# Masking three of eight expert blocks on the vector engines in place of a gate product on TensorE

## The chip, the core and the metric

The kernel runs on one core of a Trainium2 chip. Its engines run side by side, each through its own queue in order: TensorE (PE, matrix products; its weight loads are shown as PEld), VectorE (DVE), ScalarE (ACT), GpSimd (POOL), and SyncE (SP), which here only starts transfers. They wait for each other by semaphores. The metric is the time of one execution on the device in microseconds.

## What is computed

The input is x, 8 sequences of 256 tokens with 128 numbers each. The output is x plus two terms of the normalized x: an attention without a softmax, with a decaying causal mask, and a mixture of 32 experts, each token going to one of them.

```
xn  = layernorm(x)
q, k, v = split(xn @ W_qkv.T + b_qkv)
M   = where(i >= j, 0.99 ** (i - j), 0)
att = ((q @ k.T) / sqrt(128) * M) @ v
...
e   = argmax(xn @ router_w.T + router_b)           # one of 32 experts for each token
h   = relu(xn @ weights1[e] + bias1[e])            # 32 hidden units
ffn = relu(h @ weights2[e] + bias2[e])
out = x + att + ffn
```

## The kernel before

The 2048 tokens are worked on in four groups of 512 (g = 0 to 3). Activations lie transposed: features on the 128 partitions, tokens along the columns. Each number is kept as a high part, rounded to the matrix format, and a low part, the rest; a product of two such matrices is three products on TensorE (high by high, high by low, low by high).

The experts are computed densely and the wrong ones are set to zero. The 32 experts of 32 hidden units make 1024 hidden rows, in eight blocks of 128 rows (four experts each). For block b of a group, `hidden(g, b)` makes three products of w1 and x into one of three PSUM buffers `ps_hid`. `hidden_gate(g, b)` (L552) adds a fourth product: `gate` (biases of the experts, with +2^120 or -2^120 as the upper limit) by `route`, the one-hot choice of each token in three copies. It adds the bias for a token's own expert and a huge negative number for all others, so that a ReLU leaves zero there. Then ScalarE writes the high part `hid_hi` = relu(ps_hid) (L295), VectorE the low part `hid_lo` = max(ps_hid, 0) - hid_hi (L375), and `output(g, b)` or, in the last group, `last_output(b)` makes three products of w2 with them into `ps_y`, over all eight blocks. A buffer of `ps_hid` is free for the third block after it once `hid_lo` is written.

Around this run, for the same and the next group (n = g + 1): on VectorE the statistics of the normalization (`norm_stats`), on GpSimd the reciprocal root `rstd` (`norm_scale`, L243), on VectorE the normalized x (`norm_apply`, four pieces, L394), on TensorE the transposes (L598), on ScalarE the evacuation of x and its high part (`evacuate_x`), on VectorE its low part (`split_x`). `row_products` gives the values and the router's logits. VectorE finds the maximum, compares, ranks and writes the one-hot (`rank_top`: `top`, `is_top`, `rank`, `top_rank`, `onehot`); TensorE transposes it (`spread_route`, L615) and ScalarE evacuates it as `route`. Keys, scores and attention are products of split matrices too; the low halves `keyT_lo`, `sc_lo` and `v_lo` are made on GpSimd (L254, L260, L248).

The order on each engine is written out by hand, one program for each engine, with a loop over the groups; what an engine does not find ready holds up all that is behind it. `ps_xk` is one PSUM buffer that the transposes, the route and the keys use in turn.

## Time and profile before

| what | us |
|---|---|
| median of 3 runs | 95.29 (94.72 to 95.41) |
| the profiled execution | 94.97 |
| its span, from the first instruction to the last | 93.20 |
| TensorE busy in the span | 84.6 |
| VectorE, ScalarE, GpSimd busy | 57.9, 37.0, 20.4 |

The span is what the trace covers; 1.77 us of the execution lie around it. Busy times of TensorE count from an instruction's start to a modelled end, and neighbours overlap. The clock that TensorE was granted is 0.996 of full speed.

### The profile page before, as it was taken

To read this page: it belongs to the slowest core of one execution; us is meant where nothing else is said; L and a number is where in the kernel's file an instruction comes from. 1 tells how busy PE (TensorE), PEld (TensorE's weight loads), DVE (VectorE), ACT (ScalarE), POOL (GpSimd) and SP (SyncE) were. 2 spreads that over 40 slices of the span, in tenths; PEclk is the share of its full clock that TensorE was granted. 3 is DMA by queue.
4 is the path that set the end of the run, shared out by engine and by line. 5 is a ranking of instruction groups with operands and counts; after the bars stand their busy time and mean duration, and the time that the engine had idled before them with its cause. 6 is when DMAs were issued, how large, how long until landed. Compare 5 with 4: busy or idle time off the path is not lost.

```text
span 93.2 us, 1296 instructions
## 1 busy us (share of the span) xinstructions
PE 84.6 (91%) x437; PEld 65.3 (70%) x437; DVE 57.9 (62%) x155; ACT 37.0 (40%) x73; POOL 20.4 (22%) x27
## 2 busy tenths in 40 slices
PE   5958899669799999999999999999999998999960
PEld 5936696336678796766787967667878676878950
DVE  0065539794969995719689957187897174283530
ACT  0515630984074207452642074526520745243100
POOL 4017060485005001260050002610500023005000
PEclk9999999999999999999999999999999999999998
DMA  1999950000000000020000000200000002000003
GB/s 22 199 305 414 441 222 0 0 0 0 4 0 7 0 0 0 0 113 0 0 4 7 0 0 0 113 0 0 0 0 7 0 0 113 0 0 0 0 0 113
DMA packets 2181, 4.85 MB, mean 52 GB/s; under 512 B 256, under 2 KB 1136, under 8 KB 2048
## 3 DMA queue, kind: packets, MB, share of 16 engines
q1 hardware_dynamic: 1728, 4.42, 12.8%
q10 hardware_dynamic: 400, 0.28, 1.1%
q0 software_dynamic: 48, 0.08, 0.6%
q8 instruction: 3, 0.05, 0.2%
q14 instruction: 2, 0.02, 0.1%
HBM read 3.73 MB, written 1.05 MB: 51 GB/s over the span
## 4 chain that ended last, share of the span: by engine, by line
PE 76%; DVE 10%; DMA 5%; issue 2%; ACT 2%; POOL 1%; DVEq 1%
PE ps_hid L552 7%; PE ps_hid L544 7%; PE ps_hid L546 6%; PE ps_hid L545 6%; PE ps_y L564 6%; PE ps_y L566 5%; PE ps_y L563 5%; DMA x<-in_x 5%; PE ps_xk L598 5%; PE ps_a L606 3%; PE ps_b L606 3%; DVE hid_lo L375 2%; PE ps_b L639 2%; PE ps_att L652 2%; DVE stats L380 2%
## 5 line engine op out<-in xcount | busy, mean ns | idle before, releaser
L375 DVE SCALAR_TENSOR_TENSOR hid_lo<-ps_hid,hid_hi 128x512 fp32r<-128x512 f32 x32 | 21.7, 689 | 12.6 <-ACT hid_hi L295 12.3
L295 ACT ACTIVATE hid_hi<-ps_hid 128x512 fp32r<-128x512 f32 x32 | 19.0, 598 | 22.1 <-PE ps_hid L552 22.1
L544 PE MATMUL ps_hid<-xT_hi,w_hi 128*128 128x512 f32 x32 | 13.7, 430 | 0.9 <-DVE w_lo L496 0.9
L563 PE MATMUL ps_y<-hid_hi,w_hi 128*128 128x512 f32 x24 | 12.8, 535 | 0.0
L545 PE MATMUL ps_hid<-xT_lo,w_hi 128*128 128x512 f32 x32 | 12.7, 398 | 0.0
L546 PE MATMUL ps_hid<-xT_hi,w_lo 128*128 128x512 f32 x32 | 12.6, 394 | 0.0
L552 PE MATMUL ps_hid<-route,gate 96*128 96x512 bf16 x32 | 11.6, 389 | 0.8 <-DVE gate L490 0.8
L260 POOL TENSOR_TENSOR sc_lo<-sc,sc_hi 128x512 fp32r<-128x512 f32 x4 | 5.1, 1276 | 20.8 <-ACT sc_hi L323 20.8
L564 PE MATMUL ps_y<-hid_hi,w_lo 128*128 128x512 f32 x24 | 9.5, 395 | 0.0
L566 PE MATMUL ps_y<-hid_lo,w_hi 128*128 128x512 f32 x24 | 9.5, 394 | 0.0
L394 DVE TENSOR_SCALAR xn<-x,mv,rstd 128x128 f32<-128x128 f32 x16 | 4.8, 360 | 6.7 <-POOL rstd L243 6.7
L552 PEld LDWEIGHTS ps_hid<-route,gate 96*128 96x128 bf16 x32 | 2.8, 97 | 8.4 <-issue 6.3
L248 POOL TENSOR_TENSOR v_lo<-v,v_hi 128x256 fp32r<-128x256 f32 x4 | 3.5, 864 | 21.9 <-ACT v_hi L306 21.9
L544 PEld LDWEIGHTS ps_hid<-xT_hi,w_hi 128*128 128x128 f32 x32 | 6.2, 193 | 2.2 <-issue 1.3
L318 ACT ACTIVATE route<-ps_xk 96x512 bf16<-96x512 f32 x4 | 2.4, 592 | 12.5 <-PE ps_xk L615 12.5
L546 PEld LDWEIGHTS ps_hid<-xT_hi,w_lo 128*128 128x128 f32 x32 | 6.1, 192 | 1.5
L380 DVE BATCH_NORM_STATS2 stats<-x 128x6 f32<-128x128 f32 x16 | 3.5, 279 | 5.5 <-DMA x<-in_x 5.5
L545 PEld LDWEIGHTS ps_hid<-xT_lo,w_hi 128*128 128x128 f32 x32 | 6.2, 194 | 0.9
L658 PE MATMUL ps_hid<-ones 128*128 128x128 f32 x22 | 5.6, 435 | 1.0 <-POOL ones L237 1.0
L300 ACT ACTIVATE xT<-ps_xk 128x512 f32<-128x512 f32 x4 | 2.4, 598 | 8.5 <-PE ps_b L639 7.7
L658 PEld LDWEIGHTS ps_hid<-ones 128*128 128x128 f32 x22 | 5.1, 334 | 1.0 <-POOL ones L237 1.0
L563 PEld LDWEIGHTS ps_y<-hid_hi,w_hi 128*128 128x128 f32 x24 | 4.7, 195 | 0.8
(119 smaller groups left out, 162.8 us busy)
## 6 DMA issues: line engine op xcount, KB each, us to landing
w<-in_w SPq DMA_DIRECT2D x2, 512.0 KB, 7.4
x_byT<-in_xT SPq DMA_DIRECT2D x1, 1024.0 KB, 10.8
x<-in_x SPq DMA_DIRECT2D x1, 768.0 KB, 9.1
outT_d<-outT SPq DMA_DIRECT2D x3, 256.0 KB, 2.5
x<-in_x SPq DMA_DIRECT2D x1, 256.0 KB, 4.8
outT_d<-outT SPq DMA_DIRECT2D x2, 128.0 KB, 2.1
wattn<-in_wattn ACTq DMA_DIRECT2D x1, 129.0 KB, 4.9
const<-in_const SPq DMA_DIRECT2D x1, 128.0 KB, 7.7
```

Of the source, the lines that this page charges most:

```text
L295: act.activation(hid_hi[:, b, :], ps_hid[k % RP][:], ACT.Relu).then_inc(hid_hi_ready, 1)
L375: dve.scalar_tensor_tensor(hid_lo[:, b, :], ps_hid[k % RP][:], 0.0, hid_hi[:, b, :].bitcast(F32), ALU.max, ALU.subtract).then_inc(hid_lo_r ...
L380: part = dve.bn_stats(stats[:, t, :], x[:, n * GT + t * P:n * GT + (t + 1) * P])
L544: pe.matmul(acc, w1_hi[:, w], cols(xT_hi, g), start=True, stop=False)
L545: pe.matmul(acc, w1_hi[:, w], cols(xT_lo, g), start=False, stop=False)
L546: pe.matmul(acc, w1_lo[:, w], cols(xT_hi, g), start=False, stop=False)
L552: pe.matmul(ps_hid[k % RP][:], gate[:, b * EB:(b + 1) * EB, :].rearrange("p e h -> p (e h)"), cols(route, g), start=False, stop=True).then ...
L563: pe.matmul(ps_y[:], w2_hi[:, w], hid_hi[:, b, :], start=False, stop=False)
L564: pe.matmul(ps_y[:], w2_lo[:, w], hid_hi[:, b, :], start=False, stop=False)
L566: pe.matmul(ps_y[:], w2_hi[:, w], hid_lo[:, b, :], start=False, stop=b == NB - 1).then_inc(hid_used, 1)
L606: part = pe.matmul(bank[:, (t % 2) * SEQ:(t % 2) * SEQ + VW], xT[:, t, :], row_w[:], start=True, stop=True)
L658: pe.matmul(ps_hid[0][:, 0:P], ones[:], ones[:], start=True, stop=True)
```

## The change

Blocks 2, 4 and 5 of each group (`APART`) get no gate product. ScalarE evacuates them with the ReLU and a bias column (`hidden_apart`, into `hid`), which frees the PSUM buffer. A new product (`spread_index`) spreads each token's expert index over all partitions, ScalarE evacuates it (`index`, in `ps_xk`'s turn between the route and the keys). VectorE compares the index with each row's own expert and multiplies (`mask`, into `routed`), ScalarE writes the high part (`hidden_hi_apart`), GpSimd the low part (`hidden_lo_apart`). `hid` and `routed` have two buffers each.

The order changes too: on GpSimd the reciprocal root goes ahead of the keys' split; on VectorE the low part of block 6 goes behind the ranking, and that of the next group's block 0 ahead of the attention's sum; on TensorE the attention products go behind the gates of the next group. The waits of the products ask for `hid_ready` or `apart_lo_ready` where the block is one of the three.

GpSimd's program in group 0, from the split of the values (`v_lo`) to that of the next group's values; first before:

```order
L248 TENSOR_TENSOR v_lo<-v,v_hi 128x256
L254 TENSOR_TENSOR keyT_lo<-keyT,keyT_hi 128x256
L243 TENSOR_TENSOR rstd<-var_eps,minus_half 128x4
L260 TENSOR_TENSOR sc_lo<-sc,sc_hi 128x512
L248 TENSOR_TENSOR v_lo<-v,v_hi 128x256
```

The same place of GpSimd's program with the change (L276 is the root, L287 the keys, L293 the scores):

```order
L281 TENSOR_TENSOR v_lo<-v,v_hi 128x256
L276 TENSOR_TENSOR rstd<-var_eps,minus_half 128x4
L287 TENSOR_TENSOR keyT_lo<-keyT,keyT_hi 128x256
L271 TENSOR_TENSOR hid_lo<-routed,hid_hi 128x512 x2
L293 TENSOR_TENSOR sc_lo<-sc,sc_hi 128x512
L271 TENSOR_TENSOR hid_lo<-routed,hid_hi 128x512
L281 TENSOR_TENSOR v_lo<-v,v_hi 128x256
```

The root stands ahead of the keys; the splits of blocks 2 and 4 stand ahead of the scores', that of block 5 behind it.

VectorE's program in group 0, from the masked scores (`sc`) to the ranking and the next low part; first before:

```order
L449 SCALAR_TENSOR_TENSOR sc<-ps_b,route_rows,const 128x128 x2
L375 SCALAR_TENSOR_TENSOR hid_lo<-ps_hid,hid_hi 128x512
L400 TENSOR_TENSOR xT_lo<-ps_xk,xT_hi 128x512
L375 SCALAR_TENSOR_TENSOR hid_lo<-ps_hid,hid_hi 128x512
L406 TENSOR_TENSOR route_rows<-ps_a,row_b 128x66
L406 TENSOR_TENSOR route_rows<-ps_b,row_b 128x66
L424 TENSOR_REDUCE top<-route_rows 128x4
L426 TENSOR_TENSOR is_top<-route_rows,top 128x128
L429 TENSOR_TENSOR rank<-is_top,const 128x128
L433 TENSOR_REDUCE top_rank<-rank 128x4
L436 TENSOR_TENSOR onehot<-rank,top_rank 128x384
L375 SCALAR_TENSOR_TENSOR hid_lo<-ps_hid,hid_hi 128x512
```

The same place of VectorE's program with the change:

```order
L519 SCALAR_TENSOR_TENSOR sc<-ps_b,route_rows,const 128x128 x2
L445 SCALAR_TENSOR_TENSOR routed<-index,const,hid 128x512
L470 TENSOR_TENSOR xT_lo<-ps_xk,xT_hi 128x512
L476 TENSOR_TENSOR route_rows<-ps_a,row_b 128x66
L476 TENSOR_TENSOR route_rows<-ps_b,row_b 128x66
L494 TENSOR_REDUCE top<-route_rows 128x4
L496 TENSOR_TENSOR is_top<-route_rows,top 128x128
L499 TENSOR_TENSOR rank<-is_top,const 128x128
L503 TENSOR_REDUCE top_rank<-rank 128x4
L506 TENSOR_TENSOR onehot<-rank,top_rank 128x384
L437 SCALAR_TENSOR_TENSOR hid_lo<-ps_hid,hid_hi 128x512 x2
```

The mask of block 5 stands where its low part was, and the low part of block 6 went from ahead of the routing rows to behind the one-hot.

```diff
+APART = (2, 4, 5)
...
+    c[:, C_EXPERT:C_RANK] = E - (EB * np.arange(NB)[None, :] + np.arange(P)[:, None] // H)
+    c[:, C_RANK] = E - np.arange(P) % E
...
+        b1_col = sb("b1_col", [P, NB])
+        spread = sb("spread", [E, P], BF16)
...
+        index = sb("index", [P, TOK], BF16)
+        hid = sb("hid", [P, 2, GT])
+        routed = sb("routed", [P, 2, GT])
...
+            def hidden_lo_apart(g, b):
+                k = g * NB + b
+                m = apart(k)
+                wait(pool, apart_hi_ready, m + 1)
+                wait(pool, hid_used, k + 1 - RH)
+                pool.tensor_tensor(hid_lo[:, b, :], routed[:, m % 2, :], hid_hi[:, b, :].bitcast(F32),
+                                   ALU.subtract).then_inc(apart_lo_ready, 1)
...
+                if g < last:
+                    norm_scale(g + 1)
                 split_keys(g)
-                if g < last:
-                    norm_scale(g + 1)
+                hidden_lo_apart(g, 2)
+                hidden_lo_apart(g, 4)
                 split_scores(g)
+                hidden_lo_apart(g, 5)
...
+            def hidden_apart(g, b):
+                k = g * NB + b
+                m = apart(k)
+                wait(act, apart_mm, m + 1)
+                wait(act, routed_ready, m - 1)
+                act.activation(hid[:, m % 2, :], ps_hid[k % RP][:], ACT.Relu,
+                               bias=b1_col[:, b:b + 1]).then_inc(hid_ready, 1)
+            def hidden_hi_apart(g, b):
+                k = g * NB + b
+                m = apart(k)
+                wait(act, routed_ready, m + 1)
+                wait(act, hid_used, k + 1 - RH)
+                act.activation(hid_hi[:, b, :], routed[:, m % 2, :], ACT.Copy).then_inc(apart_hi_ready, 1)
...
+            def evacuate_index(n):
+                wait(act, index_mm, n + 1)
+                act.activation(cols(index, n), ps_xk[:], ACT.Copy).then_inc(index_ready, 1)
...
+            act.wait_ge(b1_in, 16)
             for g in range(NG):
                 n = g + 1
                 if g == 0:
+                    evacuate_index(g)
                     hidden_hi(g, 1)
-                    hidden_hi(g, 2)
+                    hidden_apart(g, 2)
                 evacuate_keys(g)
                 hidden_hi(g, 3)
-                hidden_hi(g, 4)
+                hidden_hi_apart(g, 2)
+                hidden_apart(g, 4)
                 if g < last:
                     evacuate_x(n)
-                hidden_hi(g, 5)
+                hidden_hi_apart(g, 4)
                 scores_hi(g)
+                hidden_apart(g, 5)
+                hidden_hi_apart(g, 5)
                 hidden_hi(g, 6)
                 hidden_hi(g, 7)
                 if g < last:
                     evacuate_route(n)
                     hidden_hi(n, 0)
+                    evacuate_index(n)
+                    hidden_hi(n, 1)
                     value_hi(n)
-                    hidden_hi(n, 1)
-                    hidden_hi(n, 2)
+                    hidden_apart(n, 2)
...
+            def mask(g, b):
+                m = apart(g * NB + b)
+                wait(dve, index_ready, g + 1)
+                wait(dve, hid_ready, m + 1)
+                wait(dve, apart_lo_ready, m - 1)
+                dve.scalar_tensor_tensor(routed[:, m % 2, :], cols(index, g), const[:, C_EXPERT + b:C_EXPERT + b + 1],
+                                         hid[:, m % 2, :], ALU.is_equal, ALU.mult).then_inc(routed_ready, 1)
...
+            dve.tensor_copy(spread[:], const[0:E, C_RANK:C_MASK].broadcast_to([E, P])).then_inc(spread_ready, 1)
...
-                hidden_lo(g, 4)
+                mask(g, 4)
                 mask_scores(g)
-                hidden_lo(g, 5)
+                mask(g, 5)
                 if g < last:
                     split_x(n)
-                hidden_lo(g, 6)
                 if g < last:
                     evacuate_route_rows(n)
                     rank_top(n)
+                hidden_lo(g, 6)
                 hidden_lo(g, 7)
                 if g < last:
                     evacuate_values(n)
                     if n < last:
                         norm_stats(n + 1)
+                if g < last:
+                    hidden_lo(n, 0)
                 add_attention(g)
                 if g < last:
-                    hidden_lo(n, 0)
                     hidden_lo(n, 1)
                     combine(g)
-                    hidden_lo(n, 2)
+                    mask(n, 2)
...
+                done = b in APART
+                if k >= RP and (b - RP) % NB in APART:
+                    wait(pe, hid_ready, apart(k + 1 - RP))
+                else:
+                    wait(pe, hid_lo_ready, together(k + 1 - RP))
                 wait(pe, xT_lo_ready, g + 1)
                 pe.matmul(acc, w1_hi[:, w], cols(xT_hi, g), start=True, stop=False)
                 pe.matmul(acc, w1_hi[:, w], cols(xT_lo, g), start=False, stop=False)
-                pe.matmul(acc, w1_lo[:, w], cols(xT_hi, g), start=False, stop=False)
+                product = pe.matmul(acc, w1_lo[:, w], cols(xT_hi, g), start=False, stop=done)
+                if done:
+                    product.then_inc(apart_mm, 1)
...
+            def spread_index(n):
+                wait(pe, spread_ready, 1)
+                wait(pe, route_ready, n + 1)
+                pe.matmul(ps_xk[:], spread[:], route[0:E, n * GT:(n + 1) * GT], start=True, stop=True).then_inc(index_mm, 1)
             def key_products(n):
-                wait(pe, route_ready, n + 1)
+                wait(pe, index_ready, n + 1)
...
+            spread_index(0)
+            for b in (0, 1):
...
-                hidden_gate(g, 4)
                 write_y(g, 1)
                 if g < last:
                     transpose_x(n)
                 score_products(g)
                 hidden(g, 5)
-                hidden_gate(g, 5)
                 write_y(g, 2)
                 hidden(g, 6)
                 hidden_gate(g, 6)
@@ -710,18 +805,18 @@
                 write_y(g, 4)
                 if g < last:
                     hidden(n, 0)
-                attention_products(g)
                 write_y(g, 5)
                 if g < last:
                     spread_route(n)
                     hidden(n, 1)
                     hidden_gate(n, 0)
                     hidden_gate(n, 1)
+                    spread_index(n)
+                attention_products(g)
                 write_y(g, 6)
                 write_y(g, 7)
                 if g < last:
                     hidden(n, 2)
-                    hidden_gate(n, 2)
```

## Rows read from the trace of the kernel before

**Rows 1.** Page, part 4: the chain that ended last, by engine.

```profile
PE 76%; DVE 10%; DMA 5%; issue 2%; ACT 2%; POOL 1%; DVEq 1%
```

**Rows 2.** Groups by line: count, busy us, mean ns, idle us before.

```profile
L552 PE MATMUL ps_hid<-route,gate 96*128 96x512 bf16 x32 | 11.6, 389 | 0.8 <-DVE gate L490 0.8
...
L260 POOL TENSOR_TENSOR sc_lo<-sc,sc_hi 128x512 fp32r<-128x512 f32 x4 | 5.1, 1276 | 20.8 <-ACT sc_hi L323 20.8
...
L394 DVE TENSOR_SCALAR xn<-x,mv,rstd 128x128 f32<-128x128 f32 x16 | 4.8, 360 | 6.7 <-POOL rstd L243 6.7
...
L312 ACT ACTIVATE keyT<-ps_xk,u_col 128x512 f32<-128x512 f32 x4 | 2.8, 691 | 0.3
```

**Rows 3.** Timeline, block 4 of group 1: start us, us.

```profile
41.60 0.39 PE L552 MATMUL ps_hid<-route,gate 96*128 96x512 bf16 x1
...
42.30 0.39 PE L566 MATMUL ps_y<-hid_lo,w_hi 128*128 128x512 f32 x1
...
42.62 1.01 PE L598 MATMUL ps_xk<-const,xn 128*128 128x128 f32 x4
```

**Rows 4.** Timeline of the start, and durations of L248 (min/median/max).

```profile
8.57 0.63 DVE L394 TENSOR_SCALAR xn<-x,mv,rstd 128x128 f32<-128x128 f32 x1
...
8.64 0.48 POOL L268 TENSOR_TENSOR bias_rest<-bias_rest,bias_parts 32x160 f32<-32x160 f32 x1 [0.36 <-ACT bias_parts L335]
...
18.83 0.68 DVE L496 TENSOR_TENSOR w_lo<-w,w_hi 128x512 fp32r<-128x512 f32 x1
...
18.87 1.24 POOL L248 TENSOR_TENSOR v_lo<-v,v_hi 128x256 fp32r<-128x256 f32 x1
...
L248 POOL TENSOR_TENSOR v_lo<-v,v_hi x4: 739/739/1239, 18.9 to 74.4; 128x256 fp32r<-128x256 f32 x4
```

**Rows 5.** Timeline from the first gate products to the first score products.

```profile
17.18 0.81 PE L552 MATMUL ps_hid<-route,gate 96*128 96x512 bf16 x3 [0.78 <-DVE gate L490]
...
18.09 0.41 ACT L306 ACTIVATE v_hi<-v 128x256 fp32r<-128x256 f32 x1
...
22.19 1.01 POOL L243 TENSOR_TENSOR rstd<-var_eps,minus_half 128x4 f32<-128x4 f32 x1 [0.97 <-DVE var_eps L388]
...
23.41 1.12 DVE L394 TENSOR_SCALAR xn<-x,mv,rstd 128x128 f32<-128x128 f32 x4 [1.30 <-POOL rstd L243]
...
24.79 0.36 PE L635 MATMUL ps_a<-xT_hi,keyT_hi 128*128 128x256 f32 x1
```

**Rows 6.** Timeline of group 1 from block 5 on.

```profile
44.65 0.48 PE L544 MATMUL ps_hid<-xT_hi,w_hi 128*128 128x512 f32 x1
...
46.44 0.64 ACT L323 ACTIVATE sc_hi<-sc 128x512 fp32r<-128x512 f32 x1
...
48.72 0.22 DVE L406 TENSOR_TENSOR route_rows<-ps_a,row_b 128x66 f32<-128x66 f32 x1
...
50.40 0.56 DVE L436 TENSOR_TENSOR onehot<-rank,top_rank 128x384 bf16<-128x384 f32 x1
...
51.40 0.28 PE L649 MATMUL ps_att<-sc_hi,v_hi 128*128 128x256 f32 x1
...
52.46 0.48 PE L563 MATMUL ps_y<-hid_hi,w_hi 128*128 128x512 f32 x1
...
53.24 0.39 PE L615 MATMUL ps_xk<-ident_bf,onehot 128*96 128x128 bf16 x4
...
54.31 0.60 PE L552 MATMUL ps_hid<-route,gate 96*128 96x512 bf16 x2
```

**Rows 7.** Timeline of the last group from block 5 on.

```profile
81.51 0.48 PE L544 MATMUL ps_hid<-xT_hi,w_hi 128*128 128x512 f32 x1
...
83.23 0.63 ACT L323 ACTIVATE sc_hi<-sc 128x512 fp32r<-128x512 f32 x1
...
83.94 1.29 POOL L260 TENSOR_TENSOR sc_lo<-sc,sc_hi 128x512 fp32r<-128x512 f32 x1 [5.38 <-ACT sc_hi L323]
...
86.54 0.28 PE L649 MATMUL ps_att<-sc_hi,v_hi 128*128 128x256 f32 x1
```

More of the change, by code:

```diff
@@ L83, in wait, with apart, together, build @@
         eng.wait_ge(sem, value)
-def build(nc, x_d, xT_d, wattn_d, wvr_d, bvr_d, w1_d, w2_d, b_d, const_d, out_d):
+def apart(k):
+    return k // NB * len(APART) + sum(b < k % NB for b in APART)
+def together(k):
+    return k - apart(k)
+def build(nc, x_d, xT_d, wattn_d, wvr_d, bvr_d, w1_d, w2_d, b_d, b1_d, const_d, out_d):
     with ExitStack() as ctx:
@@ L577, in last_output @@
                         pe.matmul(last_y(h), bias_parts[:, 0:D], half(route, h), start=True, stop=False)
-                wait(pe, hid_hi_ready, k + 1)
+                if b in APART:
+                    wait(pe, apart_hi_ready, apart(k + 1))
+                else:
+                    wait(pe, hid_hi_ready, together(k + 1))
                 if b < NB - 1:
@@ L583, in last_output @@
                         pe.matmul(last_y(h), w2_lo[:, w], hid_hi[:, b, piece], start=False, stop=False)
[L584 removed]
+                if b in APART:
+                    wait(pe, apart_lo_ready, apart(k + 1))
+                else:
+                    wait(pe, hid_lo_ready, together(k + 1))
                 for h, piece in enumerate(pieces):
@@ L680, in _ @@
             pe.wait_ge(gate_ready, 1)
-            for b in range(LEAD):
+            spread_index(0)
+            for b in (0, 1):
                 hidden_gate(0, b)
```

36 lines of the change are left out of this document (24 added, 12 removed).

## The prediction

> **What bounds the kernel now.** I read the chain that ended last first: TensorE holds three quarters of it [rows 1]. Then the groups by line, for what one of each operation takes [rows 2]. Then the timeline of a group of 512 tokens. Its products follow one another without a gap: from the gate product of block 4 at 41.60 us to the third product after it, at 42.30, are three steps of 0.233 us [rows 3]. That step, and not the 389 ns of a gate product's row, is what one product costs, because matmuls overlap. The only small gap of this stretch stands ahead of the transposes: the product that starts at 42.30 should free TensorE at 42.53, and they start at 42.62. So TensorE is the bound. A product taken off is worth 0.23 us, as long as no other engine becomes late. VectorE, ScalarE and GpSimd have slack, but the change draws on it everywhere.
>
> **Products taken off.** Each group loses three gate products (blocks 2, 4, 5) and gains one that spreads the expert index: 2 x 0.23 = 0.46 us. The reciprocal root, moved ahead of the keys' split, ends VectorE's wait for it (6.7 us in four waits [rows 2]); TensorE gains 0.09 us by that, at the transposes of groups 1 and 2. If that were all, the change would be worth about 4 x 0.46 = 1.9 us and a little more.
>
> **What is added, and its cover.** The masks on VectorE have two inputs in SBUF; the nearest row with two such inputs and 512 columns takes 0.68 us [rows 4], the same as the operation that they replace. ScalarE's evacuation with a bias column is priced at 0.69 us, as the keys' [rows 2], and its second copy at 0.64, as the scores' [rows 6]. GpSimd's three splits a group cost 1.28 us each [rows 2]. The index evacuation costs no more than that. All of it fits in the engines' idle time: GpSimd's work in a group, now one split of 1.28, two of 0.74 [rows 4] and a root of 1.0 [rows 5], doubles to 7.6 us, beside 60 full products (14 us) and the smaller ones on TensorE. What matters is who waits for whom. The small DMA of the bias columns and the cast of the rank column cost nothing: both fall into waits of their engines in the first 8 us, and the data is wanted ten microseconds later. If the cast falls into the first reciprocal root, it may cost 0.1.
>
> **The port.** Two places of the trace show VectorE and GpSimd in each other's way [rows 4]. GpSimd's split of the first values starts at 18.87 us, beside VectorE's w_lo (two SBUF inputs, until 19.51), and takes 1239 ns where the other three take 739: it stood 0.5 us, nearly all the overlap. And VectorE's second xn at 8.57 takes 0.63 us where the mean of all is 0.36 [rows 2]: GpSimd's subtraction at 8.64 went first, and xn ended 0.08 us after it. So one excludes the other for a whole instruction, and a GpSimd operation that waits gets in between two of VectorE. Operations with one PSUM input, such as hid_lo, do not suffer. What no row shows is a VectorE operation with two SBUF inputs held up by GpSimd. Its cost lies between nothing and the rest of a split, up to 1.28 us. I take the exclusion to work both ways, since the rows show it in one direction for each kind. The Trainium skill ("SBUF — State Buffer", Who interferes with whom) says the same: an instruction of VectorE with two SBUF inputs and a GpSimd instruction that reads SBUF exclude each other, and whichever issues second blocks fully. By that rule the sum is the one below; by the two shown directions alone it would be the second rival.
>
> This speaks against the change. The masks, the comparison with the maximum, the rank and the one-hot all have two SBUF inputs, xn is of the kind that was held up, and GpSimd gets twelve operations of 1.28 us more.
>
> **The start (estimate +2.1 us).** [rows 5] The index product pushes the first gate product from 17.18 to 17.41, so ScalarE's value copy ends at 18.73. GpSimd's value split still starts at 18.87, but VectorE's w_lo comes only at 19.06: now w_lo stands, until 19.61, and ends at 20.15 instead of 19.51. The work behind it is late by 0.65: the statistics of group 1, and the reciprocal root, 22.84 to 23.85 instead of 22.19 to 23.20. Here the new order on GpSimd hurts. The root stands at the head of its queue and waits for VectorE, and behind it the keys' split (0.74, as the values'; ready at about 21.2) and block 2's split (1.28, ready at about 22.5) pile up. They come out just when VectorE wants to write xn. Between the pieces of xn GpSimd gets in twice: keys to 24.55, first piece of xn, split to 25.85, then three pieces of some 0.25. The last ends at about 26.6 (before: 23.41 + 1.12 = 24.53). The score products follow the last piece by 0.26 us; they start at about 26.85 instead of 24.79. TensorE has nothing else there: from w_lo's end at 20.15 it has 14 products that need no transposes, 3.3 us, and runs out at about 23.5. The two gate products saved ahead of this point are lost in the same wait.
>
> **The middle of a group (estimate +0.68 us, three times).** [rows 6] I count from the first product of block 5 (44.65 in group 1). GpSimd splits block 4 from 2.02 to 3.30, because ScalarE's copy for it stands behind the evacuation of the next x. ScalarE copies the scores from about 1.85 (before: 46.44, so 1.79) and then evacuates block 5 until 3.08. The mask of block 5 is thus due at 3.11, stands until 3.30, and ends at 3.85. The split of the scores then takes GpSimd to about 5.05. VectorE does the split of x and begins the routing rows at 4.39; undisturbed, the one-hot would end 2.24 us later (48.72 to 50.96), at 6.63. But at 5.10, when the comparison with the maximum is due, block 5's split, ready since 4.6, has just taken the port, until 6.3. The one-hot ends some 1.1 us late, at 7.70.
> TensorE wants the one-hot at: before 53.24, so 8.59; less one gate product and the attention products (51.40 to 52.46, 1.06 us), which now stand behind: 7.30. It waits until 7.8. Block 1 of the next group then needs the low half of block 6, which now stands behind the ranking on VectorE: it ends at 8.30, and block 1's three products run from 8.35 to 9.05. Undisturbed, the gate products would start 1.07 us after the spread (54.31 - 53.24), at 8.37. So 0.68 us are lost. Without the port, one-hot and low half would be ready at 6.6 and 7.2 and nothing would stand. The rest of the group has room: the masks' outputs are due at TensorE 1 to 3 us after they are ready, and the index is evacuated 2 us ahead of the key products.
>
> **The end (estimate +0.85 us).** [rows 7] In the last group there are no transposes and no routing, so the chain through four engines is exposed. From block 5 at 81.51 the scores' copy runs 1.72 to 2.35, their split 2.43 to 3.72, and block 5's evacuation ends at 2.94. The mask stands until 3.72 and ends at 4.27; ScalarE's copy ends at 4.95, GpSimd's split at 6.3. TensorE is at block 5's output 5.03 (86.54) less one gate product = 4.80, and after two of three products, at 5.27, wants the low half. It waits 1.08 us, less 0.23 for the gate product. Without the port the wait is still 0.45.
>
> **Sum.** Start +2.1; groups 0 and 1: -0.46 - 0.09 + 0.68 = +0.13 each; group 2 to block 5 of the last: -0.46 + 0.68 = +0.22; the end +0.85. Together +3.4 us on the profiled execution's 94.97: 98.4 us. That execution lies 0.32 us under the median of the three runs (95.29), within their spread. About 1% is what a measurement of this kernel can tell from no change.
>
> **The rivals.**
> No exclusion for the new work (faster): the value split's 0.5 us and xn's 0.3 us were accidents of the start. Then the start costs 0.31 (index product and evacuation ahead of block 1 on ScalarE), the groups give 0.55, 0.55 and 0.46, and the end costs 0.45 - 0.23 = 0.22: 94.97 - 1.03 = 93.9. Against it stand both rows of the port; for it, that each is a single event. It decides if xn of group 1 is not held up.
> Only xn is held up: two-input operations go on beside GpSimd. The start costs 1.7 (keys and split between the pieces of xn, but no late w_lo), the rest as in the case above: 94.97 + 1.7 - 1.56 + 0.22 = 95.3, no change.
> GpSimd keeps the port from one instruction to the next: the scores' split goes ahead of block 5's mask, which then ends at 5.1 and not 3.85, and the one-hot at 8.55. Each of three groups loses 0.85 more: 98.4 + 2.55 = 101.0. The pair keys and root of before lies back to back on GpSimd, but VectorE wanted nothing there, so the trace doesn't decide.
>
> **How the numbers follow.** Exclusion both ways, 98.4: 0.55, with a range of its own of 97.6 to 99.2, as the order in which the port is granted moves each of the three stalls by some 0.2. No exclusion: 0.18. Only xn: 0.15. GpSimd keeps the port: 0.12. The range leaves out the last one and takes in the first three, 93.8 to 99.3. Faster by over 1% is most of the second case, 0.15; within 1% the rest of it and nearly all of the third, 0.18; slower 0.67.
>
> **What the profile after would show.** xn of group 1 held up, the last piece ending near 26.6, with GpSimd's keys and hid_lo between its pieces; in the later groups the comparison with the maximum (or the rank) lasting over 1 us; the spread of the route late, at 7.8 us after block 5; at the end TensorE waiting about 1 us for GpSimd's hid_lo. If these operations keep their 0.3 us, the first rival holds. I am wrong as well if a wait stands at the key products or at block 4's output, where I see room.

## The result, and the profile after

The changed kernel takes 99.47 us (99.35 to 99.68, four runs), the kernel before 95.27 us beside it (94.72 to 95.41): a ratio of 1.047, with an interval of 1.044 to 1.050. It is slower, as forecast, but 1.1 us above the forecast and 0.2 us above the range. The profiled execution took 99.68 us with a span of 97.6 us. Medians, ranges and ratios here and below leave out executions more than 1.5% above the fastest of their kernel, and no duration is read from the profiled execution of the kernel with the lengthened code (below), which ran at a granted clock of 0.60 and took 138.5 us.

To see where the 4.71 us against the profiled execution of before (94.97 us) went, I cut both executions at the same marks: the start of block 5's first product in each group, the end of the last output operation, the end of the span, the end of the run.

| stretch | before, us | after, us | difference | forecast |
|---|---|---|---|---|
| start to block 5 of group 0 | 25.93 | 27.74 | +1.81 | +2.1 |
| group 0 to 1 | 18.72 | 18.81 | +0.09 | +0.13 |
| group 1 to 2 | 18.72 | 18.81 | +0.09 | +0.13 |
| group 2 to 3 | 18.14 | 18.86 | +0.72 | +0.22 |
| block 5 of the last group to the last output operation | 8.96 | 9.94 | +0.98 | +0.85 |
| last output operation to the end of the span | 2.7 | 3.5 | +0.8 | 0 |
| run less span | 1.8 | 2.0 | +0.2 | 0 |

Four of the seven lines are within 0.3 us of the forecast. The step from group 2 to 3 is not, and the last two lines were in no sum at all. (They go by the trace's full span, 97.64 us; the expectations below have 3.4 and 2.1 us, 0.7 and 0.3 more than before, from the rounded 97.6.)

The groups by line, after (columns as in [rows 2]; L445 is the mask, L271 GpSimd's split of a masked block, L496 the comparison with the maximum):

```profile
L271 POOL TENSOR_TENSOR hid_lo<-routed,hid_hi 128x512 fp32r<-128x512 f32 x12 | 15.5, 1290 | 14.1 <-ACT hid_hi L347 14.1
...
L445 DVE SCALAR_TENSOR_TENSOR routed<-index,const,hid 128x512 f32<-128x512 bf16 x12 | 9.5, 790 | 10.3 <-issue 6.6 <-ACT hid L339 3.7
...
L630 PE MATMUL ps_hid<-route,gate 96*128 96x512 bf16 x20 | 7.4, 402 | 0.0
L464 DVE TENSOR_SCALAR xn<-x,mv,rstd 128x128 f32<-128x128 f32 x16 | 6.8, 487 | 2.1 <-POOL rstd L276 2.1
L293 POOL TENSOR_TENSOR sc_lo<-sc,sc_hi 128x512 fp32r<-128x512 f32 x4 | 6.7, 1665 | 0.4 <-ACT sc_hi L379 0.4
...
L496 DVE TENSOR_TENSOR is_top<-route_rows,top 128x128 f32<-128x128 f32 x4 | 4.3, 1070 | 0.1
```

Twelve gate products are gone (20, where [rows 2] has 32). xn has lost its wait for the root but each piece takes 487 ns and not 360, the scores' split 1665 and not 1276, the comparison 1070 as the mean of four, of which the one at the start took 293. VectorE and GpSimd stand in each other's way, in both directions.

The start, timeline of after (start us, us, engine, line), to set beside [rows 4, 5]:

```profile
18.76 0.73 POOL L281 TENSOR_TENSOR v_lo<-v,v_hi 128x256 fp32r<-128x256 f32 x1
19.02 1.02 DVE L567 TENSOR_TENSOR w_lo<-w,w_hi 128x512 fp32r<-128x512 f32 x1
...
19.31 0.47 PE L718 MATMUL ps_xk<-xT_hi,g_hi 128*128 128x512 f32 x1 [1.35 <-ACT index L374]
...
22.77 1.01 POOL L276 TENSOR_TENSOR rstd<-var_eps,minus_half 128x4 f32<-128x4 f32 x1 [3.29 <-DVE var_eps L458]
...
23.76 0.74 POOL L287 TENSOR_TENSOR keyT_lo<-keyT,keyT_hi 128x256 fp32r<-128x256 f32 x1
...
23.99 2.34 DVE L464 TENSOR_SCALAR xn<-x,mv,rstd 128x128 f32<-128x128 f32 x4 [1.30 <-POOL rstd L276]
...
24.45 1.28 POOL L271 TENSOR_TENSOR hid_lo<-routed,hid_hi 128x512 fp32r<-128x512 f32 x1
...
26.59 0.36 PE L731 MATMUL ps_a<-xT_hi,keyT_hi 128*128 128x256 f32 x1
```

The order of the value split and w_lo has turned: now w_lo stands (1.02 us where it took 0.68) and v_lo keeps its 0.73. Keys and block 2's split run between the pieces of xn, which take 2.34 us and not 1.12. The last piece ends at 26.33 and the score products start at 26.59, against 24.79 before. Ahead of that the key products stood 1.35 us for the index, which cost nothing of its own here: TensorE still runs out of work before xn is there.

The middle of group 1, timeline of after (block 5's first product at 46.55):

```profile
48.57 1.27 POOL L271 TENSOR_TENSOR hid_lo<-routed,hid_hi 128x512 fp32r<-128x512 f32 x1 [3.12 <-ACT hid_hi L347]
...
49.68 0.75 DVE L445 SCALAR_TENSOR_TENSOR routed<-index,const,hid 128x512 f32<-128x512 bf16 x1 [1.45 <-issue]
49.80 1.79 POOL L293 TENSOR_TENSOR sc_lo<-sc,sc_hi 128x512 fp32r<-128x512 f32 x1
...
51.54 1.30 POOL L271 TENSOR_TENSOR hid_lo<-routed,hid_hi 128x512 fp32r<-128x512 f32 x1
51.66 1.33 DVE L496 TENSOR_TENSOR is_top<-route_rows,top 128x128 f32<-128x128 f32 x1
...
53.67 0.56 DVE L506 TENSOR_TENSOR onehot<-rank,top_rank 128x384 bf16<-128x384 f32 x1
...
54.28 0.42 PE L705 MATMUL ps_xk<-ident_bf,onehot 128*96 128x128 bf16 x4 [0.34 <-DVE onehot L506]
...
54.88 0.50 PE L620 MATMUL ps_hid<-xT_hi,w_hi 128*128 128x512 f32 x1 [0.18 <-DVE hid_lo L437]
```

Read as a relay. GpSimd's split of block 4 holds block 5's mask until 49.84; the mask ends at 50.43 and has held the scores' split, which so takes 1.79 us; block 5's split follows at once and holds the comparison with the maximum for 1.33 us. The one-hot ends 7.68 us after block 5's first product, and TensorE waits for it and then for block 6's low half.

The end, timeline of after, beside [rows 7]:

```profile
86.64 1.30 POOL L293 TENSOR_TENSOR sc_lo<-sc,sc_hi 128x512 fp32r<-128x512 f32 x1 [0.42 <-ACT sc_hi L379]
...
87.23 1.25 DVE L445 SCALAR_TENSOR_TENSOR routed<-index,const,hid 128x512 f32<-128x512 bf16 x1 [1.33 <-issue]
...
89.23 1.28 POOL L271 TENSOR_TENSOR hid_lo<-routed,hid_hi 128x512 fp32r<-128x512 f32 x1 [1.29 <-ACT hid_hi L347]
...
90.56 0.38 PE L679 MATMUL ps_y<-hid_lo,w_hi 128*128 128x256 f32 x1 [0.62 <-POOL hid_lo L271]
```

The mask takes 1.25 us beside the scores' split, and TensorE stands until GpSimd's split ends at 90.51.

The close was the surprise. The DMA queues of after, in windows of 94 to 96, 96 to 98 and 97 to 100 us (q1 carries the stores, q14 instructions; packets, MB, share):

```profile
q1 hardware_dynamic: 279, 0.25, 37.9%
q14 instruction: 1, 0.01, 3.8%
...
q1 hardware_dynamic: 9, 0.01, 1.2%
...
q14 instruction: 1, 0.01, 1.1%
```

The last store, in two transfers, is 288 packets. An 8 KB packet of instructions is fetched in their midst, and nine of them come behind the rest, after 96.5 us, 0.8 us after the one before. A second one comes after the end of the span. Before has neither. The wait for the stores' landing, before and then after (line, us in total, times, longest):

```profile
SPq L87 <- DMA outT_d<-outT: 1.8, 1, 1.8
```

```profile
SPq L103 <- DMA outT_d<-outT: 2.6, 1, 2.6
```

### The profile page after: what moved, and what is told of

The parts are those of the page before. It is cut to its first block, busy times and chain, and to the rows that moved or that the text cites. A ratio compares the mean times of both kernels' runs of the same rounds, so it can differ in the third digit from the quotient of the medians.

```text
span 97.6 us, 1344 instructions
## 1 busy us (share of the span) xinstructions
PE 85.3 (87%) x429; PEld 65.4 (67%) x429; DVE 64.4 (66%) x156; ACT 46.5 (48%) x89; POOL 36.8 (38%) x39
## 4 chain that ended last, share of the span: by engine, by line
issue 38%; POOL 25%; DVE 12%; PE 11%; DMA 5%; ACT 3%; POOLq 2%; DVEq 0%; ACTq 0%
POOL hid_lo L271 12%; POOL sc_lo L293 6%; DMA x<-in_x 5%; POOL rstd L276 3%; POOL keyT_lo L287 2%; POOL v_lo L281 2%; PE ps_xk L688 2%; DVE xn L464 2%; DVE stats L450 2%; PE ps_a L696 1%; POOLq L103 1%; ACT xT L352 1%; DVE gate L561 1%; PE ps_hid L754 1%; PE ps_b L696 1%
## 5 line engine op out<-in xcount | busy, mean ns | idle before, releaser
L271 POOL TENSOR_TENSOR hid_lo<-routed,hid_hi 128x512 fp32r<-128x512 f32 x12 | 15.5, 1290 | 14.1 <-ACT hid_hi L347 14.1
L445 DVE SCALAR_TENSOR_TENSOR routed<-index,const,hid 128x512 f32<-128x512 bf16 x12 | 9.5, 790 | 10.3 <-issue 6.6
L437 DVE SCALAR_TENSOR_TENSOR hid_lo<-ps_hid,hid_hi 128x512 fp32r<-128x512 f32 x20 | 13.3, 683 | 3.4 <-ACT hid_hi L332 3.4
L332 ACT ACTIVATE hid_hi<-ps_hid 128x512 fp32r<-128x512 f32 x20 | 11.8, 594 | 4.4 <-PE ps_hid L630 4.4
L339 ACT ACTIVATE hid<-ps_hid,b_col 128x512 f32<-128x512 f32 x12 | 8.3, 688 | 9.3 <-PE ps_hid L622 9.3
L644 PE MATMUL ps_y<-hid_hi,w_hi 128*128 128x512 f32 x24 | 11.6, 483 | 0.0
L347 ACT ACTIVATE hid_hi<-routed 128x512 fp32r<-128x512 f32 x12 | 7.6, 633 | 4.9 <-DVE routed L445 4.9
L464 DVE TENSOR_SCALAR xn<-x,mv,rstd 128x128 f32<-128x128 f32 x16 | 6.8, 487 | 2.1 <-POOL rstd L276 2.1
L630 PE MATMUL ps_hid<-route,gate 96*128 96x512 bf16 x20 | 7.4, 402 | 0.0
L293 POOL TENSOR_TENSOR sc_lo<-sc,sc_hi 128x512 fp32r<-128x512 f32 x4 | 6.7, 1665 | 0.4 <-ACT sc_hi L379 0.4
```

The costliest lines, as they stand in the source:

```text
L271: pool.tensor_tensor(hid_lo[:, b, :], routed[:, m % 2, :], hid_hi[:, b, :].bitcast(F32), ALU.subtract).then_inc(apart_lo_ready, 1)
L293: pool.tensor_tensor(sc0_lo[:], sc0[:], sc0_hi[:].bitcast(F32), ALU.subtract).then_inc(sc_lo_ready, 1)
L332: act.activation(hid_hi[:, b, :], ps_hid[k % RP][:], ACT.Relu).then_inc(hid_hi_ready, 1)
L437: dve.scalar_tensor_tensor(hid_lo[:, b, :], ps_hid[k % RP][:], 0.0, hid_hi[:, b, :].bitcast(F32), ALU.max, ALU.subtract).then_inc(hid_lo_r ...
L445: dve.scalar_tensor_tensor(routed[:, m % 2, :], cols(index, g), const[:, C_EXPERT + b:C_EXPERT + b + 1], hid[:, m % 2, :], ALU.is_equal, A ...
L464: dve.tensor_scalar(xn[:, t, :], x[:, n * GT + t * P:n * GT + (t + 1) * P], mv[:, t, 0:1], rstd[:, t:t + 1], ALU.subtract, ALU.mult).then_ ...
```

## The experiments

Times are medians with the range; the kernel before beside them was between 95.21 and 95.46 us. Where I say "step", it is block 5 to block 5 of the next group.

**Gate products alone.** The kernel before without the gate products of blocks 2, 4 and 5; it leaves out these blocks' masks and bias.

```diff
+                done = b in (2, 4, 5) and k != 2
...
-                hidden_gate(g, 4)
...
-                hidden_gate(g, 5)
...
-                    hidden_gate(n, 2)
```

> The kernel before without the gate products of blocks 2, 4 and 5 (that of block 2 in group 0 stays), with nothing in their place: the masks and biases of these blocks are left out of the computation. If TensorE is the bound as the prediction said, 11 products of 0.233 us fall away, of which block 4's in group 0 stands ahead of the wait at the transposes: 10 x 0.233 = 2.3 us faster. If VectorE's wait for the reciprocal root paces the groups, less than 1 us.

Measured 93.27 us (93.07 to 93.72), ratio 0.980 (0.973 to 0.987), which is 1.9 us less and not the 2.3 that I expected. The first two steps are 18.26 and not 18.72, 0.46 us less for three products of 0.23. The one ahead of the transposes bought nothing, since the transposes still waited for xn: their row still lasts 1.01 us, and TensorE stands 0.31 us ahead of it and not 0.09. In the step to the last group, which has no transposes, all three count: 17.46 for 18.14. A product is worth what TensorE's rows say wherever nothing else is late.

**The root alone**, ahead of the keys' split in all groups, and in groups 1 and 2 only (the edit of the second):

```diff
+                if 0 < g < last:
+                    norm_scale(g + 1)
                 split_keys(g)
-                if g < last:
-                    norm_scale(g + 1)
+                if g == 0:
+                    norm_scale(1)
```

> The kernel before with only the reciprocal root ahead of the keys' split, in all groups. The trace after shows the four transposes of a later group in 0.35 us where the kernel before needs 0.89, because the pieces of xn paced them. By that, groups 1 and 2 give about 0.6 us each; at the start the keys' split comes between the pieces of xn and costs 0.5 to 0.7: together 0.5 to 0.7 us faster. By the prediction's figure (0.09 at each transposes) and the same cost at the start: 0.3 to 0.5 us slower.

> The kernel before with the reciprocal root ahead of the keys' split from group 1 on; group 0 keeps the old order. If the pieces of xn paced the transposes: about 1.2 us faster than before. By the prediction's figure: 0.2 us faster. If the port plays no part at the start, the same time as with the root ahead in all groups; if it does, 0.5 to 0.7 us less than that.

Measured 94.11 us (0.989, 0.982 to 0.996) in all groups and 93.95 us (0.988, 0.980 to 0.995) in the later ones. The first two steps are 18.10 and not 18.72, which is 0.62 us each, seven times my 0.09; the third, without transposes, stays at 18.15. The transposes of the second kernel, in its timeline:

```profile
60.78 0.60 PE L600 MATMUL ps_xk<-const,xn 128*128 128x128 f32 x4
61.13 0.37 PE L637 MATMUL ps_a<-xT_hi,keyT_hi 128*128 128x256 f32 x1
```

They last 0.35 us to the first score product; in before that was 0.89 us, behind the row of 1.01 us in [rows 3]. Four transposes in one row had hidden that each waited for its piece of xn. At the start the keys' split between the pieces of xn cost 0.2 us (10.33 us from VectorE's build of the gate table to block 5, against 10.11 where group 0 keeps its order), not the 0.5 to 0.7 that I expected. The second is the best version that computes everything, if not clearly ahead of the first: 1.2% under the kernel before, and 5.5 us under the changed one.

**The small additions alone** (bias columns' DMA, wider constants, cast, semaphores):

> The kernel before with the change's small additions alone: the DMA of the bias columns, nine more columns of constants, the cast of the rank column and eight more semaphores. In the changed kernel the stretch from the last output operation to the end of the span is 0.7 us longer and the time around the span 0.3 us longer. If these additions cause it, this kernel is 0.3 to 1.0 us slower than before; if not, the time is the same within 0.2 us.

Measured 95.39 us (94.91 to 96.04, ten runs), ratio 1.000 (0.996 to 1.004). They cost nothing, as forecast, and 2.6 us lie between the last output operation and the end of the span. They are not the close.

**GpSimd that only writes.** The twelve splits replaced by memsets of about their length; the blocks' low halves are left out.

```diff
-                pool.tensor_tensor(hid_lo[:, b, :], routed[:, m % 2, :], hid_hi[:, b, :].bitcast(F32),
-                                   ALU.subtract).then_inc(apart_lo_ready, 1)
+                for part in range(3):
+                    done = pool.memset(junk[:, 3 * m + part, :], 0.0)
+                done.then_inc(apart_lo_ready, 1)
...
```

> The changed kernel with GpSimd's three splits a group replaced by three memsets each into a spare buffer (some 1.3 us of work that reads nothing), at the same place of its queue and with the same waits; the low parts of blocks 2, 4 and 5 are left out, the products use the high part twice. Port theory (VectorE's two-input operations and GpSimd's reads exclude each other): the comparison with the maximum is back at 0.3 us in the later groups, and the step from block 5 to block 5 of the next group falls from 18.81 to about 18.0: 2.4 to 3.5 us faster than the changed kernel, 96 to 97. Queue theory (the long chain and the full GpSimd queue cost the time, the port only shows): within 0.5 us of the changed kernel.

Measured 97.68 us (97.52 to 98.89), 1.027 (1.018 to 1.036). Two places of its timeline, and the durations of xn (min/median/max):

```profile
24.42 2.53 DVE L466 TENSOR_SCALAR xn<-x,mv,rstd 128x128 f32<-128x128 f32 x4 [1.30 <-POOL rstd L278]
24.85 1.45 POOL L273 MEMSET junk<- 128x512 bf16 x3
...
51.32 1.45 POOL L273 MEMSET junk<- 128x512 bf16 x3
51.44 0.29 DVE L498 TENSOR_TENSOR is_top<-route_rows,top 128x128 f32<-128x128 f32 x1
...
L466 DVE TENSOR_SCALAR xn<-x,mv,rstd x16: 330/344/1960, 8.7 to 61.7; 128x128 f32<-128x128 f32 x16
```

The comparison with the maximum runs beside the memsets in 0.29 us, and steps fall to 17.98 us. xn is held by them all the same. So two kinds of hold are at work: the two-input operations of VectorE are held by what GpSimd reads, xn by memsets too. Its first piece took 1.96 us, from 24.42 to 26.38: it waited for the keys' split (until 24.91) and then for all three memsets (until 26.30). Here VectorE did not get in between two instructions of GpSimd, as the mask did at 49.84 in the changed kernel. The time is above my 96 to 97 because xn, and with it the start, stayed late: block 5 of group 0 comes at 28.36 us, against 27.74 in the changed kernel, 0.4 us of it with a later gate table.

**The ranking unblocked.** Block 5's split waits for the one-hot, and the attention products go back ahead of the spread:

```diff
+                if g < last:
+                    pool.wait_ge(onehot_ready, g + 2)
                 hidden_lo_apart(g, 5)
...
-                write_y(g, 5)
+                    attention_products(g)
...
                     spread_index(n)
-                attention_products(g)
+                    write_y(g, 5)
...
```

> The changed kernel with block 5's split on GpSimd waiting for the one-hot, and on TensorE the attention products back ahead of the route's spread, block 5's output behind the index product; the last group is unchanged. Port theory: the ranking runs undisturbed, and the steps from block 5 to block 5 fall from 18.81 to 18.0 or less: 2.4 us faster than the changed kernel, 97.1. Queue theory: block 5's split comes 1 us later and its output with it, so the time stays or rises.

Measured 97.82 us (97.00 to 98.31), 1.023 (1.013 to 1.034). The comparison, from that line's durations (min/median/max), keeps its 291 ns in every group; in the changed kernel the median of the four was 1326:

```profile
L498 DVE TENSOR_TENSOR is_top<-route_rows,top x4: 291/291/291, 14.8 to 69.3; 128x128 f32<-128x128 f32 x4
```

Steps are 17.95 us as expected, 0.86 less than the changed kernel's 18.81; this is what the two edits give together. The time is 0.7 us above what I expected; its first x arrived 5.2 us after its issue, against 4.6 in the changed kernel's profile, and this arrival moves whole runs (below).

**The index once.** The same kernel, with the index spread in group 0 only; the masks of the other groups use group 0's index.

```diff
-                    evacuate_index(n)
...
-                    spread_index(n)
...
-                wait(dve, index_ready, g + 1)
+                wait(dve, index_ready, 1)
...
```

> The kernel with the ranking unblocked (98.06 us, steps of 17.95 us from group to group), less the index product and its evacuation in groups 1 to 3, where the masks use group 0's index. It leaves out these groups' own indices, so the masks there are group 0's. Theory (the 0.31 us by which that step lies above the step with the root moved less three gate products, 18.10 - 0.46 = 17.64 us, is the index product of 0.23 us and its neighbours): steps of 17.65 to 17.72 us, a run of 97.1 to 97.4 us. Rival (the 0.31 us is a wait of the masked blocks somewhere else): steps of 17.9 us, 97.9 us.

Measured 95.97 us (95.76 to 96.46), 1.007 (1.003 to 1.010), steps of 17.43 us: 0.52 less for one product, more than I had put on it (steps of 17.65 to 17.72, 97.1 to 97.4 us). 17.43 is near the 18.10 of the root alone less three gate products (17.40). TensorE around the spread, first with the index, then without:

```profile
55.02 0.60 PE L632 MATMUL ps_hid<-route,gate 96*128 96x512 bf16 x2
55.56 0.39 PE L716 MATMUL ps_xk<-route,spread 32*128 32x512 bf16 x1
55.88 0.50 PE L646 MATMUL ps_y<-hid_hi,w_hi 128*128 128x512 f32 x1
56.21 0.40 PE L647 MATMUL ps_y<-hid_hi,w_lo 128*128 128x512 f32 x1
```

```profile
54.08 0.60 PE L631 MATMUL ps_hid<-route,gate 96*128 96x512 bf16 x2
54.33 0.58 PE L645 MATMUL ps_y<-hid_hi,w_hi 128*128 128x512 f32 x1
54.75 0.39 PE L646 MATMUL ps_y<-hid_hi,w_lo 128*128 128x512 f32 x1
```

From the gate products to the output's second product it is 1.19 us with the index product and 0.67 without. The product over 32 rows, between one over 96 and one over 128, costs 0.52 us and not the 0.23 of a product among its like. What in it costs this was not tested. The trace shows that the weight loads of the index product and of the one behind it begin only with their products (55.56 and 55.88), while without the index the output's load begins at 54.30, right behind the start of the last gate product.

**Two blocks masked** (2 and 4), block 5 by its gate product:

```diff
-APART = (2, 4, 5)
+APART = (2, 4)
...
```

> The changed kernel with blocks 2 and 4 alone masked; block 5 has its gate product again. Port theory: no split of block 5 meets the ranking or the end, so a step is that of the kernel with only the root moved (18.10) less one product net (0.23) plus what the index product's neighbours cost (0.3), about 18.2, and the end is back at 8.7 to 9.0 us: 3 us faster than the changed kernel, 96.4. If every masked block costs alike: a third of the changed kernel's loss in the groups goes, 0.7 us.

Measured 96.49 us (96.30 to 96.52), 1.010 (1.007 to 1.014): steps of 18.2 us and 8.95 us from block 5 to the end, all as expected. With block 5 back on its gate product, the relay in the middle and at the end is gone; the start stays late.

**The start unblocked.** Group 0's root goes behind the keys' split as before, and GpSimd splits blocks only once xn is written:

```diff
-                if g < last:
+                if 0 < g < last:
                     norm_scale(g + 1)
                 split_keys(g)
+                if g == 0:
+                    norm_scale(1)
+                    pool.wait_ge(xn_ready, 2 * NT)
                 hidden_lo_apart(g, 2)
```

> The changed kernel with another order on GpSimd in group 0 alone: the keys' split ahead of the reciprocal root, and block 2's split only when all of xn is written. Port theory: the pieces of xn of group 1 run undisturbed, block 5 of group 0 starts at 26.4 instead of 27.7, 1.3 us faster than the changed kernel (98.1). If xn's late end is only VectorE's own delay (the late w_lo, the mask): no more than 0.3 us.

Measured 99.47 us (98.87 to 99.69), 1.041 (1.036 to 1.046): nothing gained, against 98.1 expected. But in its profile block 5 starts 10.83 us after VectorE's build of the gate table and 12.05 in the changed kernel's; the gate table itself came 0.87 us later, with the first x (5.5 us from issue to landing, against 4.6). So I ran both once more on one chip:

> The changed kernel once more, as the measure for the next run on the same chip: 99.3 to 99.7 us, the first product of block 5 in group 0 starting 12.05 us after VectorE's build of the gate table (27.74 - 15.69 in its first profile).

> The kernel with the start unblocked (group 0's root ahead as in the kernel before, behind the keys' split, and xn written before GpSimd splits the blocks) once more, beside the changed kernel on the same chip. Theory (GpSimd between the pieces of xn costs the start what its profile shows, 12.05 - 10.83 = 1.2 us from the gate table to block 5, and its equal median of 99.47 us came from a later arrival of the first x, 5.5 us after its issue against 4.6): 1.0 to 1.3 us faster than the changed kernel, 98.2 to 98.5 us, unless the late arrival belongs to the kernel. Rival (the wait comes back at the next place, so that the end doesn't move): the same as the changed kernel within 0.3 us, with a step of over 18.84 us or an end of over 9.94 us.

The changed kernel took 100.16 us (99.62 to 100.73), a ratio of 1.052 (1.048 to 1.056), above the 99.3 to 99.7 that I expected, the other 98.92 us (98.34 to 99.25), 1.037 (1.032 to 1.043). It is 1.2 us faster, as expected, with the steps (18.81 us) and the end (9.91 us) of the changed kernel, and from gate table to block 5 it needs 10.86 us against 12.59. Half a microsecond of that difference is not the hold: in this profile of the changed kernel TensorE's granted clock was at its lower level, 1.2 GHz, from 19.2 to 26.0 us, in its first one (12.05 us) only from 19.9 to 23.4. The other 1.2 us are the hold, as the kernel with the start unblocked needs 10.86 us with the clock low from 20.9 to 24.4 and 10.83 us, in its first profile, with the full clock from 16 to 28 us. Its start, in the timeline:

```profile
24.55 1.12 DVE L467 TENSOR_SCALAR xn<-x,mv,rstd 128x128 f32<-128x128 f32 x4 [1.30 <-POOL rstd L276]
25.58 0.69 DVE L440 SCALAR_TENSOR_TENSOR hid_lo<-ps_hid,hid_hi 128x512 fp32r<-128x512 f32 x1
25.74 1.28 POOL L271 TENSOR_TENSOR hid_lo<-routed,hid_hi 128x512 fp32r<-128x512 f32 x1 [1.40 <-DVE xn L467]
26.18 1.39 DVE L448 SCALAR_TENSOR_TENSOR routed<-index,const,hid 128x512 f32<-128x512 bf16 x1
```

xn has its 1.12 us back; now the mask of block 4 stands instead, where TensorE doesn't wait for it. The hold at the start does set the end. In the first run's profile the late x took back 0.87 of the 1.2 us; no experiment tells why x comes late in some runs, and in the second pair it came later in the faster kernel (5.3 us against 4.4).

**The code alone.** To the root-ahead kernel of 93.95 us I added instructions that only wait for what has long arrived, as many as the changed kernel has more: 27 on ScalarE, 13 on VectorE, 21 on GpSimd (two waits make one instruction).

```diff
+                    for again in range(18):
+                        act.wait_ge(wattn_in, 16)
...
+                    for again in range((8, 8, 10)[g]):
+                        dve.wait_ge(mask_in, 16)
...
+                    for again in range(14):
+                        pool.wait_ge(half_set, 1)
```

> The kernel before with the reciprocal root ahead of the keys' split in groups 1 and 2 (93.95 us, with 2.71 us from the last output operation to the end of the span and 1.79 us around the span), and in it 27, 13 and 21 instructions more on ScalarE, VectorE and GpSimd that only wait for what has long arrived, as many as the changed kernel has more there. No work is added. Theory (the changed kernel's longer code makes two more fetches of 8 KB of instructions at the close, one among the packets of the last store and one after it): the same fetches appear, the end of the span comes 3.4 us after the last output operation, some 2.1 us lie around the span, and the run takes 94.7 to 95.1 us. Rival (the masked blocks' work or the other place of the outputs in the last group delays the store): 2.7 and 1.8 us as without the instructions, and 93.9 to 94.2 us.

> The same with the 27 idle instructions on ScalarE alone. If the fetch at the close is one of ScalarE's code, 3.4 us from the last output operation to the end of the span or 2.1 us around it are seen here and not with VectorE's alone; otherwise 2.7 and 1.8 us.

> The same with the 13 idle instructions on VectorE alone. If the fetch is one of VectorE's code, 3.4 us to the end of the span or 2.1 us around it are seen here and not with ScalarE's alone; otherwise 2.7 and 1.8 us. If neither shows it and all three together do, it is GpSimd's.

All three together: 95.37 us (94.87 to 95.71), 0.999 of the kernel before (0.997 to 1.002), where without them it was 0.988. So the gain of 1.2% is gone with no work added: 1.4 us by the medians and 1.1 by the ratios, where I had expected 0.7 to 1.1. Around the span lie 2.0 to 2.1 us, beside 1.8 for the kernel before. ScalarE's alone took 93.77 us, with 2.7 us at the close, and no fetch there; its steps are 18.19 us for 18.10, so some 0.2 us are the idle waits themselves. VectorE's alone took 94.91 us, with 3.4 us at the close and 1.8 around the span; its DMA window from 89 us on:

```profile
q1 hardware_dynamic: 288, 0.26, 15.1%
q14 instruction: 1, 0.01, 1.4%
issues: line engine op xcount, KB each, median us to landing
outT_d<-outT SPq DMA_DIRECT2D x2, 128.0 KB, 2.5
```

and that of the kernel without them, from 88 us on:

```profile
q1 hardware_dynamic: 288, 0.26, 15.1%
issues: line engine op xcount, KB each, median us to landing
outT_d<-outT SPq DMA_DIRECT2D x2, 128.0 KB, 2.1
```

(Of the 1.1 us between the single runs of VectorE's and ScalarE's alone 0.7 are the close; 0.6 lie ahead of block 5 of group 0, where the first x came later, and the steps take 0.2 back.) So thirteen instructions that do nothing, on VectorE, bring the fetch among the last store's packets. All other profiles agree: those with the changed kernel's 192 VectorE instructions (waits included) have a fetch beside the last store, those with 179 to 188 have none. The fetch after the span is left to GpSimd's code: it is there with all three, and with neither ScalarE's nor VectorE's alone. GpSimd's alone was not run, but the kernel with memsets has the changed kernel's code on ScalarE and VectorE and 24 instructions more on GpSimd; it has a fetch at 68 us instead, none after the span, and 1.8 us around it.

## Why the prediction was wrong

The mechanism was right: the port holds in both directions, in the places and at about the times that I gave. The one-hot ended at 7.68 us after block 5 (I gave 7.70), block 1's products started at 8.33 (8.35), the last xn ended at 26.33 (26.6). The hold worked at w_lo, the masks and the comparison, so the first two rivals fell. The third, that GpSimd keeps the port, fell at 49.84, the place that it was about: GpSimd had the scores' split ready, and VectorE's mask went in between. It is not ruled out everywhere, as xn waited through three memsets in a row. The Trainium skill ("SBUF — State Buffer", Who interferes with whom) has the hold as a lock that whoever issues first keeps for one whole instruction; the traces agree, with the comparison at 1.33 us behind GpSimd's split and the scores' split at 1.79 behind the mask. Only xn beside the memsets waited longer than for one instruction, 1.96 us, and there the measurement decides. The same section exempts two-input VectorE operations from GpSimd work that only writes, and the memsets agree, with 0.29 us.

What failed is **the sum**, in four terms.

1. **The close, priced at nothing.** I costed work and waits, and never the length of the program. 0.8 us of the last store and 0.2 us around the span, together 1.0 of the 1.3 us by which the profiled execution lies above 98.4. The lengthened code shows it without any masked block (0.7 us at the close by VectorE's waits alone). With this term alone the forecast would have been 99.4.
2. **The index product**: 0.52 us for 0.23, three times. I took the step of full products for one over 32 rows between products over 96 and 128.
3. **The ranking's wait**: 0.86 us for 0.68, three times (changed kernel less the ranking unblocked). TensorE came to the spread at 7.23 and not 7.30, and the gate products started at 9.14 and not 9.05: 1.91 us where 1.07 is undisturbed.
4. **The root**: -0.62 us for -0.09 in two steps. I compared the transposes' start with the product ahead of them and took their own 1.01 us [rows 3] for work.

By the runs a step is now 18.10 (root ahead) - 0.68 (three gate products, as in the last step of the kernel without them) + 0.52 (index) + 0.86 (ranking) = 18.80 us, where the profile has 18.81. The last two terms are differences between runs that lead up to the changed kernel, so what this tests is 18.10 - 0.68 = 17.42 against the 17.43 us of the index once. In groups 0 and 1 terms 2 and 3 against term 4 nearly cancel, so +0.09 stood beside +0.13 for the wrong reasons. In the step to the last group there is no transposing, so nothing cancels, and 0.72 stood beside 0.22. The start (+1.81 for +2.1) and the end (+0.98 for +0.85) were sized well. The other 0.3 of the 1.3 us are +0.50 in the step to the last group and +0.13 at the end, less 0.29 at the start and 0.08 in the first two steps.

I had also priced the products saved too simply: ahead of the transposes one of them was worth nothing in the kernel before, as long as xn was late. Only together with the root do all three count. One of the two waits that I had named as proof against me did come, at the key products of group 0 (1.35 us, where I saw room of 2): there ScalarE evacuates the index behind the first values. It lies under the wait for xn in the profile shown. In group 1 neither place has a wait.

## What to carry to other kernels

Before an elementwise product is moved off TensorE, look at who shares the port of the engine that gets it: here 2.8 us of saved products (12 x 0.23), less the four index products, were paid for with twelve GpSimd instructions of 1.29 us on the port that VectorE's ranking, masks and xn need. Ungroup a row with a count ahead of a wait (x4) and compare it with the same row where nothing is late, since a paced row looks like work. Add a line to every sum for the program's own length: look where instruction packets fall in the DMA queues of before, above all beside the last store.

## What the runs showed of the hardware that was not expected

- With an 8 KB packet of instructions among the last store's packets, nine of these come late and the end of the span moves by 0.7 to 0.8 us. Thirteen idle instructions on VectorE were enough to bring it there; nine more, with two blocks masked, were not. Which count tips it was not measured.
- xn is held by GpSimd's memsets (2.53 us for four pieces, behind the keys' split and three memsets; 1.12 undisturbed), and a piece waits through several in a row (1.96 us), while a comparison with two SBUF inputs runs beside it in 0.29 us.
- A product over 32 rows between others over 96 and 128 costs TensorE 0.52 us, though its row says 0.39, like theirs.
- At the start TensorE's granted clock fell to the lower level, 1.2 GHz, in parts of two slices, after the engine had stood 1.35 us for the index. The clock in the page, 40 slices of the span, of the changed kernel's first and second profile:

```profile
PEclk9999999957999999999999999999999999999999
...
PEclk9999999955699999999999999999999999999999
```

Products there start 0.43 us apart (21.12 and 21.55) and not 0.23. In the first profile this is hidden, since TensorE then waits for xn until 25.87; in the second the products take TensorE until 26.75, and the start is 0.5 us longer. The kernels with memsets and with the start unblocked stood as long for the index (1.73 us from product to product in all), and their clock stayed full from 16 to 28 us (the latter's in its first profile), so the stand alone does not explain the fall.
